# A four-stage recurrent model on one core: earlier splits of the first weights, an earlier fetch of the second chunk's x, and the first low part of x1 on VectorE

**Trace summary.** How to read it: one execution, slowest core, us unless ns; L and a number is a source line. 1 busy time by engine, 2 the same in 40 slices (tenths; PEclk the granted TensorE clock), 3 DMA queues, 4 the chain that set the end, 5 groups by cost and what they waited for, 6 DMA issues and landing times.

```text
span 1271.2 us, 81517 instructions
## 1 busy us (share of the span) xinstructions
PE 1217.7 (96%) x33812; PEld 1166.4 (92%) x33812; DVE 1134.6 (89%) x6832; ACT 700.1 (55%) x3780; POOL 383.2 (30%) x1301
## 2 busy tenths in 40 slices
PE   4799999999999999999999999999999999999984
PEld 3689999999999999999999999999999999999873
DVE  5889999999999999999999999999999989999863
ACT  3545555555555555555555555555555555555543
POOL 3112333332333333233333323333332233332222
PEclk8999999999999999999999999999999999999855
DMA  9000000000000000000000000000000000000000
GB/s 301 6 7 11 8 13 10 13 12 12 11 9 13 11 13 12 12 11 9 13 10 13 13 11 13 9 12 10 13 13 11 13 9 11 7 9 9 6 7 8
DMA packets 34627, 22.62 MB, mean 18 GB/s; under 512 B 19280, under 2 KB 33232, under 8 KB 34256
## 3 DMA queue, kind: packets, MB, share of 16 engines
q1 hardware_dynamic: 33024, 17.31, 4.7%
q10 hardware_dynamic: 1232, 0.10, 0.1%
HBM read 13.20 MB, written 4.19 MB: 14 GB/s over the span
## 4 chain that ended last, share of the span: by engine, by line
PE 91%; DVE 5%; issue 1%; SPq 1%; ACT 1%; DMA 1%; POOLq 0%; POOL 0%; DVEq 0%
PE fo_ps L778 20%; PE up_ps L778 20%; PE ig_ps L778 20%; PE tok_ps L778 17%; PE scan_ps L778 14%; SPq L302 1%; DVE gate_sums L705 1%; DMA x_in<-x_dram 1%; PE tok_ps L859 0%; DVE gated L732 0%; DVE s_pre L739 0%; ACT cell_gates L467 0%; DVE parts L722 0%; DVE moe_sum L605 0%; DVE h_both L747 0%
## 5 line engine op out<-in xcount | busy, mean ns | idle before, releaser
L413 POOL TENSOR_TENSOR s_lo<-s_hist,s_hi 128x16 f16<-128x16 f32 x511 | 128.8, 252 | 790.8 <-ACT s_hist L484 788.8
L467 ACT ACTIVATE cell_gates<-gate_sums 128x48 f32<-128x48 f32 x512 | 124.6, 243 | 307.5 <-DVE gate_sums L705 307.4
L778 PE MATMUL fo_ps<-h_both,Wh_lo 128*128 128x8 f16 x4096 | 251.5, 167 | 14.7 <-DVE h_both L747 12.5
L778 PE MATMUL fo_ps<-h_both,Wh_hi 128*128 128x16 f16 x4096 | 250.5, 169 | 0.0
L705 DVE TENSOR_REDUCE gate_sums<-fo_ps 128x16 f32<-128x32 f32 x1024 | 190.2, 186 | 56.5 <-PE fo_ps L778 51.2
L778 PEld LDWEIGHTS fo_ps<-h_both,Wh_lo 128*128 128x128 f16 x4096 | 192.3, 96 | 43.4 <-DVE h_both L747 17.4
L778 PE MATMUL up_ps<-x_hi,W1e_hi 128*128 128x128 f16 x1024 | 194.5, 220 | 2.5 <-DVE hid_hi L619 2.0
L778 PE MATMUL up_ps<-x_lo,W1e_hi 128*128 128x128 f16 x1024 | 194.3, 220 | 0.0
L778 PE MATMUL up_ps<-x_hi,W1e_lo 128*128 128x128 f16 x1024 | 194.3, 220 | 0.0
L476 ACT ACTIVATE cell_gates<-gate_sums 128x16 f32<-128x16 f32 x512 | 110.8, 216 | 148.4 <-DVE gate_sums L705 148.4
L778 PE MATMUL ig_ps<-h_both,Wh_hi 128*128 128x16 f16 x4096 | 176.5, 169 | 0.0
(11 more groups left out here) (163 smaller groups left out, 4612.0 us busy)
## 6 DMA issues: line engine op xcount, KB each, us to landing
x_in<-x_dram SPq DMA_DIRECT2D x32, 128.0 KB, 2.5
out_dram<-y SPq DMA_DIRECT2D x64, 64.0 KB, 2.0
W1e_sb<-W1e_dram SPq DMA_DIRECT2D x4, 512.0 KB, 8.8
W2e_sb<-W2e_dram SPq DMA_DIRECT2D x4, 512.0 KB, 9.0
w_sb<-w_dram SPq DMA_DIRECT2D x3, 512.0 KB, 6.5
Wx_sb<-Wx_dram SPq DMA_DIRECT2D x1, 1024.0 KB, 8.9
Wh_sb<-Wh_dram SPq DMA_DIRECT2D x1, 1024.0 KB, 10.7
gateW<-L_W_dram SPq DMA_DIRECT2D x2, 256.0 KB, 3.3
```

The source lines that it names most:

```text
L413: pool.tensor_tensor(s_lo[:, (scan + 1) % 2], was, s_hi[:, (scan + 1) % 2], ALU.subtract)\
L467: act.activation(now[:, 0:3 * HB], gate_sums[:, s % 2, 0:3 * HB], ACT.Tanh, scale=0.5 / SCALE)\
L778: return mm(to, w, a, start=start, stop=True, skip_group_check=True)
```

**Timings so far.**

- median of 3 runs: 1275.47 us (1274.9 to 1275.66)
- the profiled execution: 1273.0 us, span 1271.2 us
- TensorE busy: 1217.7 us (96%)
- VectorE busy: 1134.6 us (89%)
- ScalarE busy: 700.1 us (55%)
- GpSimd busy: 383.2 us (30%)
- mean granted TensorE clock: 0.966

**Computes.**

```python
# L0: Haar analysis, all coefficients times one gate, synthesis: the result is v * gate
gate = sigmoid(silu(cond @ W1.T + b1) @ W2.T + b2)[:, None, :]
x = x + (x + x * gate)                                   # x1 = x * (2 + gate)
# L1: shared gated unit, and the best 2 of 8 experts
shared = (silu(x @ w1) * (x @ w3)) @ w2
s = sigmoid(concat([x, cond]) @ router_W); top2 = top_k(s + router_bias, 2)
y = gelu(x @ W1e[e]) @ W2e[e]                            # every expert e
x = x + (shared + sum_e combine[e] * y[e]) / 3           # x2
# L2: LSTM over the 512 steps
A = x_t @ Wx + b + h @ Wh; i, f, o = sigmoid(...); g = tanh(...)
c = f * c + i * g; h = o * tanh(c); x = x + h            # z
# L3: leaky recurrence over the 512 steps
gate = sigmoid(s @ Wh'.T + z_t @ Wz'.T + b); s = tanh(s * (1 - alpha) + gate * z_t)
out = x + s
```

**Change tried.** It moves four things. The turn `BEGIN - 1` is new: its splits (the router's weights and the first halves of w1 and w3) are made between the two layers of the gate network, on ScalarE after the first tanh and on VectorE after `cond_logits`. The second halves of w1 and w3, the two halves of w2 and the first experts' W1e get earlier turns. The load of the second chunk's x is issued right behind w1 and w3, ahead of w2 and all the experts' weights, instead of behind them. The low part of the first chunk's x1 is computed by VectorE; for all other chunks GpSimd does it as before.

```diff
@@ -85,6 +85,11 @@
 BEGIN, END = base(0) + X1_AT, T - PART + Y_AFTER
+
+FIRST = BEGIN - 1
+GLU_SPLIT_AT, GLU_DOWN_SPLIT_AT = (FIRST, BEGIN + 3), (-8, 3)
+UP_SPLIT_AT = (-10, -5, 2, 4, 6, 7, 9, 10)
+DOWN_SPLIT_AT = (5, 6, 8, 9, 10, 12, 13, 15)
@@ -260,14 +265,12 @@
-        SPLITS = [("router", router_p, every, every, routerW[:, 0:KD], SCALE, (w_router, 16), BEGIN)]
+        SPLITS = [("router", router_p, every, every, routerW[:, 0:KD], SCALE, (w_router, 16), FIRST)]
         for q in range(SHARED):
             cols, tiles = slice(2 * P * q, 2 * P * (q + 1)), slice(2 * q, 2 * (q + 1))
-            SPLITS += [(f"w1_{q}", w1_p, every, cols, w1_sb, SCALE, (w_glu, 32), -38 + q),
-                       (f"w3_{q}", w3_p, every, cols, w3_sb, SCALE, (w_glu, 32), -38 + q),
-                       (f"w2_{q}", w2_p, tiles, every, w2_sb, SCALE, (w_glu_down, 16), (-21, -19)[q])]
-        UP_SPLIT_AT = (0, 2, 4, 6, 7, 9, 10, 11)
-        DOWN_SPLIT_AT = (5, 6, 8, 9, 10, 12, 13, 15)
+            SPLITS += [(f"w1_{q}", w1_p, every, cols, w1_sb, SCALE, (w_glu, 32), GLU_SPLIT_AT[q]),
+                       (f"w3_{q}", w3_p, every, cols, w3_sb, SCALE, (w_glu, 32), GLU_SPLIT_AT[q]),
+                       (f"w2_{q}", w2_p, tiles, every, w2_sb, SCALE, (w_glu_down, 16), base(0) + GLU_DOWN_SPLIT_AT[q])]
@@ -310,12 +313,12 @@
             load(w3_sb[:, :, :], w3.rearrange("(k p) n -> p k n", p=P), w_glu)
+            load_x(1)
             load(w2_sb[:, :, :], w2.rearrange("(k p) n -> p k n", p=P), w_glu_down)
             for n in range(4):
...
-            load_x(1)
             load(Wx_sb[:, :, :], Wx.rearrange("(k p) n -> p k n", p=P), w_x)
@@ -379,7 +382,7 @@
-                    if v == X1_SPLIT_AT:
+                    if v == X1_SPLIT_AT and c > 0:
                         pool.wait_ge(x1_high, c + 1)
@@ -435,6 +438,8 @@
                 act.activation(sig[:, n], pre[:, n], ACT.Tanh, scale=0.5).then_inc(gate_tanh_ready, 1)
+                if n == 0:
+                    split_high(FIRST)
@@ -531,6 +536,7 @@
                     dve.tensor_copy(cond_logits[:, :], up_ps[1][:, 0, 0:E])
+                    split_low(FIRST)
@@ -665,6 +671,9 @@
+                    if v == X1_SPLIT_AT and c == 0:
+                        dve.wait_ge(x1_high, 1)
+                        dve.tensor_tensor(x1_p[1][:, 0], x1T[:, 0], x1_p[0][:, 0], ALU.subtract).then_inc(x1_low, 1)
```

**Estimate beforehand.** In the first 57 us no engine is full for long; waits for the first and second x1 stop TensorE. Gains of 3.4 + 0.9 = 4.3 us gave 1271.2 us, range 1268.6 to 1273.3.

**After the run.** Run time stayed within half a per cent, down by 0.34%.

The changed kernel takes 1270.16 us (median of 10 runs, 1268.35 to 1272.04) against 1274.62 us (10 runs, 1271.47 to 1278.19) for the kernel before on the same chips. The ratio is 0.9966, 95% interval 0.9955 to 0.9977: faster by 0.34%, between 2.9 and 5.7 us.

The account below looks back on a forecast made before the run.

Parts of the forecast that it names:

- The first x1: Prologue: with two splits (1.29 us) done during the gate network, x1T starts about 12.35 us, TensorE about 13.8, 2.4 us earlier.
- the splits would be free while the gate network runs: Gate network: the two splits standing ahead of the first x1, 1.29 us, are done while it runs.
- the way to the other side: Gate network: w1 and w3 land late, holding back the second tanh by 4 to 5 us, for about 1277 us; slower 0.03.
- The low part: First x1's low part: on VectorE about 0.42 us, instead of 1.20 us on GpSimd before TensorE starts.
- From the first matmul to the second x1: VectorE's order, not the DMA, ends the wait: 5.8 + 0.6 us after 13.8, second x1 at 20.2 instead of 23.6.
- The second router: TensorE goes on near 22.2 us instead of 25.61: 3.4 us gained, 1.6 the DMA's, the first x1's 2.4 inside.
- Behind the second router: VectorE, full from 25.6 to 30 us, has one or two splits fewer ahead of the experts: 0.6 to 1.2 us.
- the half clock there stays: Behind the second router: TensorE's half clock remains, as TensorE still idles before it.
- Nothing behind it: The 512 recurrent steps after the prologue only start earlier.
- the total of 4.3 us: Whole change: 3.4 us up to the second router plus 0.9 us behind it.

**Why the total was right and two of its terms were not.**

**The main cause.** Nearly all of the gain lies in the first 57 us and has two parts. First, the second chunk's x arrives before VectorE is ready for it. The traces show 1.7 us for that: with only this load moved, VectorE began the second x1 at 21.88 us instead of 23.61, and TensorE came back from its stop at 23.95 instead of 25.61; the kernel timed 1271.41 us against 1274.29 (ratio 0.9977, 0.9968 to 0.9987). Second, the moved splits shorten the stretch from there to the first recurrent step from 33.5 to 31.3 us, the same 31.3 in four traces of kernels with the new split order (32.9 in the fifth, where the clock fell to half once more ahead of that step); with all of the change except the load the kernel timed 1271.49 us (0.9977, 0.9967 to 0.9986). What the splits between the gate's layers add in front is 0 to 1.3 us, by execution. The sum, 1.7 + 2.2 and up to 1.3, is 3.9 to 5.2 us, and the whole change measured 0.9966 (0.9955 to 0.9977), 2.9 to 5.7 us. The timed runs bear out that both parts gain; their sizes are read from the traces, as the times are too coarse to split them.

**The first x1 (missed).** I had the first x1 at 12.35 us and the first matmul of the loop at 13.8 us, by taking 1.29 us of splits out from in front and the low part from 1.20 to 0.42 us. Measured were x1 at 14.40 and 13.33 us in two traces and the matmul at 15.79 and 14.72 us. The step that failed was that the splits would be free while the gate network runs. w1 and w3 had not landed: ScalarE sat 0.73 us in one trace and 1.71 in the other until their DMA, and the second tanh waits behind the splits in program order on both ScalarE and VectorE. From the end of the gate's first layer to the end of its second it took 3.39 and 4.37 us instead of 2.78, so the gate was held back by 0.6 and 1.6 us (0.3 and 0.4 in two traces of kernels that lack one part of the change). I had named this as the way to the other side with 4 to 5 us.

The other 1.4 us in the first trace by which the gate ended later are no step of the prediction but the gate network's start, which moves between executions of one kernel; in the second trace it came 0.7 us earlier than before the change.

The low part was mis-sized as well: GpSimd's operation takes 0.67 us and not 1.20 once VectorE makes no splits beside it, so its move to VectorE is worth 0.3 us of the 0.8 I gave it, and the splits' move the other 0.5.

The Trainium skill, DMA: Bandwidth & Descriptors, section "Queues, rings and completion order", says that each DMA engine takes the descriptors of a queue in ring order. The traces agree: in the kernel before, the second chunk's x, issued at 15.77 us behind 4 MB of experts' weights, landed only at 23.6 us; moved ahead, it was issued at 3.59 us and no engine waited for it. And w3, behind the gate's weights, the first x and w1, was there at 10.5 to 11.5 us in the four traces in which ScalarE waited for it.

**From the first matmul to the second x1 (held).** Forecast were 5.8 + 0.6 = 6.4 us; measured 6.50 (22.29 - 15.79). VectorE's own order ends this wait once the DMA doesn't. Of the 0.6 us, the 0.4 for the splits moved ahead were right. The 0.2 by which the splits were to overfill VectorE's gap during GpSimd's power (the exponential in the router) came out as 0.4, and for another reason: VectorE still waited 0.33 us for the power, which took 2.03 us on GpSimd instead of 1.65. From the first x1 to the second it is 7.89 us with the change and 7.89 us with the load alone: the 0.8 us saved between the first x1 and the first matmul are taken back here. With the low part of x1 back on GpSimd it was 8.17 us, and the time didn't change beyond the noise (0.9966 against 0.9961).

**The second router (half right).** Forecast 22.2 us and 3.4 us gained; measured 24.34 and 23.27 us, 1.3 and 2.3 us gained. The 1.6 us of the DMA in it were right (1.7 with the load alone moved); the rest failed with the first x1, and the 1.0 us between the two traces is how early the gate network started and how long ScalarE then waited for w3.

**Behind the second router (under-sized, and the clock misjudged).** I counted one or two splits fewer, 0.6 to 1.2 us, and wrote that the half clock there stays. Measured were 2.2 us. Before, TensorE ran at 1.2 GHz (granted clock 0.50) from its second router at 25.61 to 34.8 us; with the new split order its matmuls are back at full pace 4 to 6 us after that router (five traces) instead of 8 to 9 (two traces). In the old order TensorE waited 0.84 us for VectorE in between (for `hid_hi` of the second shared unit, up to 30.30 us), in the new one 0.53 us; that this difference is what brings the clock back sooner is likely but not shown. VectorE then waited 0.86 us for TensorE at the first `moe_sum`. With extra matmuls that kept TensorE busy ahead of its second router and the old order untouched, that 0.86 us was gone and the stretch took 32.4 us instead of 33.5. So in the traces about half of the 2.2 us is the clock and half is VectorE's order. VectorE's half, 1.1 us, lies in the 0.6 to 1.2 I had given it; the failed step is the sentence that the half clock stays, which put the clock's 1.1 us at nothing. The times of the kernel with the extra matmuls (ratio 1.0000, 0.9988 to 1.0012) are too coarse to confirm 1.1 us. Extra matmuls in the changed kernel were not tried, but little is left there for them: the half clock lasted 1.5 us longer in one of its traces than in the other, and the third chunk's x1 came 20.9 us after the second router in both.

**Nothing behind it (held).** The 512 steps take 1189.9 us before and 1190.0 after, and 1187.7 to 1190.9 over all eight traces without regard to the order.

That the total of 4.3 us came out so well is in part luck: up to the second router the change gave 1 to 2 us less than forecast and behind it 1.3 us more, two misses that cancel.

**What to carry to other kernels.**

A prologue is worth as much as any stretch if what follows only shifts: compare each engine's time between two fixed marks (here second router to first recurrent step) across traces, and the start of the network ahead of them drops out. Put a load that ends a wait ahead of loads that are needed later, and before moving work into an earlier gap look up when its input has landed, as everything behind it in program order then waits as well. A gap of TensorE can cost more than its length when it also decides how soon the full clock is back (1.1 us in the trace here); price an operation by a row in which its neighbours do what they will do after the change (GpSimd's low part: 1.20 us beside VectorE's splits, 0.67 without); and parts of a change must be timed alone before its sum is believed.

**What was unexpected in the hardware.**

The clock around the gaps differs between executions of one kernel. The changed kernel had TensorE at half clock (1.2 GHz) from 53.9 to 57.2 us in one trace and at full clock there in another, after the same sort of idle time, and this moved the start of the recurrence from 31.3 to 32.9 us after the second router. With the load alone moved it happened twice in one execution. The Trainium skill, TensorE: Matmul & The Clock Gate, "Part 1: The HAM clock gate (the "warmup" mystery)", subsection "What's actually happening", says that the number of matmuls at half clock varies from run to run of one kernel, and it speaks of the start of a kernel. These two traces agree for the start (the first stretch at half pace ended at 30.1 us in one and 27.5 us in the other); at 53.9 us they differ in the same way in mid-kernel.

The granted clock in the profile can read 1.00 while TensorE is at half pace. Here is the kernel before in a stretch of 128-column matmuls:

```profile
16.25:20.30 4.05, 4.05 (x42) 3.92 (x42) 1.72 (x11) 1.11 (x3) 3.10 (x6) 1.00 1.10 348
```

Its matmuls of 128 columns start 0.107 us apart with 1.00 in the clock's column, as they do later at 0.50; at full pace the 72 extra matmuls of the kernel that kept TensorE busy started 0.056 us apart. In every trace the stretch before the first recorded change of the clock reads 1.00. The start-to-start time tells the level there. The same page of the Trainium skill, "Wait — 56ns, not 53.3ns?", gives 106.7 ns cold and 55.6 ns warm for 128 columns, and the traces agree with both (0.107 and 0.056 us).

The gate network's start is not fixed either: in two traces of the same changed kernel VectorE got the small `router_bias` load at 8.86 and at 6.69 us, and the gate's first layer ended at 10.73 and 8.68 us, so the whole prologue can shift by 2 us from execution to execution. In the three traces with the old order of the splits the load came at 6.6 to 7.2 us, in the five with the new one at 6.7 to 8.9; whether the change has a part in that is not shown.

GpSimd's operations take longer beside VectorE's. The subtraction of 128x256 elements that makes the low part of x1 took 1.20 us in each of the three traces in which VectorE made splits beside it and 0.67 us in the one in which VectorE was idle; the power in the router took 1.65 us with VectorE idle beside it (three traces) and 2.03 us with splits beside it (five). First the kernel before, then the changed one:

```profile
16.86 1.65 POOL L408 TENSOR_TENSOR exp_neg<-euler,neg_logits 128x8 f32<-128x8 f32 x1 [0.66 <-DVE neg_logits L697]
```

```profile
16.40 2.03 POOL L411 TENSOR_TENSOR exp_neg<-euler,neg_logits 128x8 f32<-128x8 f32 x1 [6.14 <-DVE neg_logits L706]
```

In both cases what waited for the operation started later by the same 0.5 and 0.4 us.
